# A two-layer transformer kernel: banks and order of the first layer, its feed-forward stage, and the weights of the second layer

**Profile.** The page is one execution under the profiler, slowest core; times in us unless marked ns, Lnnn a source line. Parts: engine busy times, 40 slices in busy tenths (PEclk is TensorE's granted clock), DMA queues, the critical chain, the costliest instruction groups (busy, mean ns, idle before and its releaser), DMA issues.

```text
span 581.9 us, 12964 instructions
## 1 busy us (share of the span) xinstructions
PE 485.7 (83%) x4245; PEld 365.3 (63%) x4245; DVE 365.0 (63%) x1002; ACT 288.5 (50%) x572; POOL 234.8 (40%) x280
## 2 busy tenths in 40 slices
PE   3788888977989899999999999999999964458770
PEld 2445554533445688888878888888888753436660
DVE  3687777876775576667766677666775447672220
ACT  1355555544346466766667666676666530004220
POOL 1443333432165334553345533455334010036854
PEclk9999999997998799999999999999999995579885
DMA  8500000000120000000000000000000013002322
GB/s 287 227 1 0 0 0 0 0 2 1 41 105 0 2 1 2 2 0 0 0 0 0 0 0 0 0 0 0 0 0 1 1 54 96 0 20 38 43 33 18
DMA packets 10920, 14.17 MB, mean 24 GB/s; under 512 B 913, under 2 KB 9489, under 8 KB 10513
## 3 DMA queue, kind: packets, MB, share of 16 engines
q1 hardware_dynamic: 8080, 11.71, 5.7%
q0 software_dynamic: 2816, 2.16, 2.9%
HBM read 10.66 MB, written 3.21 MB: 24 GB/s over the span
## 4 chain that ended last, share of the span: by engine, by line
PE 62%; issue 12%; DVE 11%; ACT 7%; POOL 3%; DMA 3%; SPq 0%; ACTq 0%; DVEq 0%; POOLq 0%
PE PS L311 11%; PE PS L561 7%; PE PS L532 5%; PE PS L643 4%; PE PS L571 3%; PE PS L347 3%; ACT qr L898 3%; PE PS L337 3%; PE PS L575 3%; PE PS L572 3%; PE PS L474 3%; PE PS L795 2%; PE PS L744 2%; PE PS L467 2%; POOL out L1764 2%
## 5 line engine op out<-in xcount | busy, mean ns | idle before, releaser
L1646 POOL TENSOR_TENSOR rq<-sse,mhalf 128x8 f32<-128x8 f32 x64 | 104.8, 1637 | 7.9 <-POOL sse L1642 5.7
L1257 DVE TENSOR_REDUCE ss<-sq 128x8 f32<-128x512 f32 x64 | 43.6, 682 | 49.9 <-ACT sq L901 49.8
L1642 POOL TENSOR_TENSOR sse<-ss,epsT 128x8 f32<-128x8 f32 x64 | 18.8, 294 | 131.5 <-DVE ss L1257 131.4
L561 PE MATMUL PS<-Va,EX 128*128 128x65 f32 x512 | 66.1, 278 | 3.2 <-issue 1.9
L561 PEld LDWEIGHTS PS<-Va,EX 128*128 128x128 f32 x512 | 63.5, 195 | 6.9 <-issue 3.4
L929 ACT ACTIVATE EX<-PS 128x512 f32<-128x512 f32 x64 | 36.5, 597 | 46.2 <-PE PS L537 45.8
L898 ACT ACTIVATE qr<-PS 128x512 f32<-128x512 f32 x64 | 38.9, 608 | 33.5 <-PE PS L575 33.5
L1026 ACT ACTIVATE gB<-PS,P 128x256 f32<-128x256 f32 x32 | 13.4, 470 | 70.3 <-PE PS L783 70.1
L1272 DVE TENSOR_REDUCE mnP<-PS 128x4 bf16<-128x512 f32 x64 | 42.4, 686 | 4.9 <-PE PS L618 2.2
L311 PE MATMUL PS<-K,qn 128*128 128x128 f32 x256 | 40.0, 279 | 5.8 <-ACT sq L901 4.0
L1265 DVE TENSOR_TENSOR qn<-qr,rq 128x512 f32<-128x512 f32 x64 | 42.3, 682 | 0.0
(11 more groups left out here) (213 smaller groups left out, 1094.5 us busy)
## 6 DMA issues: line engine op xcount, KB each, us to landing
FC<-in_fc SPq DMA_DIRECT2D x2, 2048.0 KB, 10.9
FC<-in_wqkv SPq DMA_DIRECT2D x1, 1536.0 KB, 7.9
rows<-R SPq DMA_DIRECT2D x1, 1088.0 KB, 5.4
out<-X SPq DMA_DIRECT2D x1, 1024.0 KB, 5.1
X<-in_x SPq DMA_DIRECT2D x1, 896.0 KB, 7.4
W<-in_w SPq DMA_DIRECT2D x2, 256.0 KB, 7.9
Wout<-in_wout SPq DMA_DIRECT2D x1, 512.0 KB, 8.9
B2S<-in_b2s SPq DMA_DIRECT2D x1, 512.0 KB, 9.7
```

Of the source, the lines that this page charges most:

```text
L561: mm = nc.tensor.matmul(PS[:, 5 + g % 2, w * i:w * i + w], EX[:, GH * g + i, :], Va[:, head1(g, i), :], start=True, stop=True)
L1257: V.tensor_reduce(ss[:, j, :], sq[:, j % 2, :].rearrange("p (h d) -> p h d", d=HD1), AX.X, ALU.add)\
L1646: Q.tensor_tensor(o, ve, mhalf[:, 0:w], ALU.pow).then_inc(s_out, 1)
```

**Starting point.**

| | value |
|---|---|
| median of 3 runs | 583.9 us (583.25 to 586.3) |
| profiled execution: its time, its span | 583.93 us, 581.9 us |
| TensorE (PE) busy | 485.7 us, 83% |
| VectorE (DVE) busy | 365.0 us, 63% |
| ScalarE (ACT) busy | 288.5 us, 50% |
| GpSimd (POOL) busy | 234.8 us, 40% |
| chain that ended last | PE 62%, issue 12%, DVE 11%, ACT 7%, POOL 3%, DMA 3% |
| mean granted TensorE clock | 0.93 of full speed |

**Task.**

```python
# layer 0
ada = (c @ W_ada + b_ada)[:, None, :]
shift1, scale1, gate1, shift2, scale2, gate2 = jnp.split(ada, 6, axis=-1)
h = _layernorm(x) * (1.0 + scale1) + shift1          # x: (16, 128, 128)
Q = (h @ Wq + bq).reshape(B, N, NHEAD, HEAD_DIM)     # K and V likewise; 16 heads of 8
scores = jnp.einsum('bqhd,bkhd->bhqk', Q, K) / np.sqrt(HEAD_DIM)
attn = jax.nn.softmax(scores, axis=-1)
attn_out = jnp.einsum('bhqk,bkhd->bqhd', attn, V).reshape(B, N, D_MODEL)
x = x + gate1 * (attn_out @ Wo + bo)
h = _layernorm(x) * (1.0 + scale2) + shift2
x = x + gate2 * (gelu(h @ W1 + b1) @ W2 + b2)        # 128 -> 512 -> 128
# layer 1
h = _ln(x, ln1_g, ln1_b) + silu(t) @ W_ada.T + b_ada
qkv = (h @ Wqkv.T).reshape(b, n, 3, H, HD)           # 16 heads of 64
q, k = _ln(q, qn_g, qn_b), _ln(k, kn_g, kn_b)        # per head
x = x + softmax(q @ k.T / sqrt(HD)) @ v @ Wout.T
gate = jax.nn.softmax(tok @ Wgate.T, axis=-1)        # tok: the 2048 rows, 8 experts
vals, idx = jax.lax.top_k(gate.T, bs // E)           # 256 rows for each expert
y = (gelu(_ln(tok[idx]) @ fc1s + b1s) @ fc2s + b2s) * vals
tok = tok.at[idx].add(y)
```

**Change tried.** In the first layer's step the turned maxima go to bank 0 instead of bank 4, and their copy comes ahead of the copy of the values on ScalarE; `scoresT0` takes over the wait for that copy; `turn_o0` and `bias_o0` move from the end of a step to the middle and the start of the next; `project_v0` goes ahead of `project_o0`, and `scores0(n, 0)` ahead of `values0(b, 0)`. The last step of TensorE is written out and interleaved with groups 0 and 1 of the feed-forward stage. Between the layers, the second item's input is turned in bank 6, the first item's queries and keys in banks 7, 6, 5 and 2, products are issued in pairs, and `norm1(2)` and `stats1(3)` change places with other work. The sums, centring and splitting of the second layer's weights go into the steps 2 to 10 of the first layer; the lower parts are made by GpSimd instead of VectorE. The diff is cut to its core and moved left by eight columns; its parts stand in the order TensorE, ScalarE, VectorE, GpSimd.

```diff
 SB = (5, 2)
+FB = (5, 2)
+TB = (7, 6, 5, 2)
...
     def turn_max0(n):
         pe.wait_ge(S["a_m"], n * 2 + 2)
-        if later(n):
-            pe.wait_ge(S["a_oT"], n * 1)
-        nc.tensor.matmul(PS[:, 4, 0:128], mnP[:, :], identb[:, :], start=True, stop=True)\
+        nc.tensor.matmul(PS[:, 0, 0:128], mnP[:, :], identb[:, :], start=True, stop=True)\
             .then_inc(S["a_mT"], 1)
...
     def add_max0(b):
-        pe.wait_ge(S["a_mTs"], b * 1 + 1)
         for i in range(GH):
             for g in range(NG):
                 mm = nc.tensor.matmul(PS[:, g, 128 * i:128 * i + 128], selb[quarter(g), i, :],
...
     def scoresT0(b):
+        pe.wait_ge(S["a_mTs"], b * 1 + 1)
         pe.wait_ge(S["a_kT"], b * 1 + 1)
         pe.wait_ge(S["a_qm"], b * 1 + 1)
         for g in range(NG):
...
             scoresT0(b)
+        if tail2:
+            turn_o0(u)
+        if attn:
             add_max0(b)
+        if scored:
+            project_v0(n)
         if tail2:
             project_o0(u)
-        if scored:
-            project_v0(n)
         if front:
             turn_x0(f)
         if tail2:
             turn_a0(u)
-        if attn:
-            values0(b, 0)
         if scored:
             scores0(n, 0)
         if attn:
+            values0(b, 0)
             values0(b, 1)
             values0(b, 2)
         if scored:
...
             project_q0(f)
-        if tail:
-            turn_o0(t)
...
     front_ff(0)
-    step0(B - 1, True, False, False, True, True)
+    scoresT0(B - 1)
+    turn_o0(B - 3)
+    add_max0(B - 1)
+    project_o0(B - 3)
     pe.wait_ge(ld_w2, 64)
+    hidden_ff(0, 0)
+    turn_a0(B - 3)
+    values0(B - 1, 0)
+    values0(B - 1, 1)
+    values0(B - 1, 2)
+    hidden_ff(0, 1)
+    values_back(B - 2)
+    values0(B - 1, 3)
+    turn_o0(B - 2)
+    front_ff(1)
+    hidden_ff(0, 2)
     project_o0(B - 2)
-    hidden_ff(0, 0)
+    out_ff(0, 0)
     turn_a0(B - 2)
+    hidden_ff(0, 3)
     values_back(B - 1)
-    hidden_ff(0, 1)
+    out_ff(0, 1)
+    hidden_ff(1, 0)
     turn_o0(B - 1)
-    front_ff(1)
+    out_ff(0, 2)
+    hidden_ff(1, 1)
     project_o0(B - 1)
-    hidden_ff(0, 2)
+    out_ff(0, 3)
     turn_a0(B - 1)
-    hidden_ff(0, 3)
-    for n in range(1, NB - 1):
-        for c in range(FC0):
-            out_ff(n - 1, c)
-            hidden_ff(n, c)
-        front_ff(n + 1)
-        tail_ff(n - 1)
...
-    def turn_x1(m):
+    hidden_ff(1, 2)
+    front_ff(2)
+    hidden_ff(1, 3)
+    tail_ff(0)
+    for c in range(FC0):
+        out_ff(1, c)
+        hidden_ff(2, c)
+    front_ff(3)
+    tail_ff(1)
+
+    def turn_x1(m, at=3):
         pe.wait_ge(S["c_xn"], m * 1 + 1)
         if later_than(m, 1):
             pe.wait_ge(S["c_v"], m * 2 - 2)
         elif m:
-            pe.wait_ge(S["c_sq"], m * 4)
-        transposed(PS[:, 3, 0:128], xn[:, :]).then_inc(S["c_xT"], 1)
+            pe.wait_ge(S["b_hT"], B // 4)
+        transposed(PS[:, at, 0:128], xn[:, :]).then_inc(S["c_xT"], 1)
...
-    def turn1(n, j, front1):
+    def turn1(n, j, front1, at=None):
...
         pe.wait_ge(S["c_qn"], n * 4 + j + 1)
-        if j < 2:
+        if at is not None:
+            pe.wait_ge(*((S["a_x1"], B), (S["c_hT"], 2), (S["b_g"], FC0 * NB - 1), (S["b_g"], FC0 * NB))[j])
+        elif j < 2:
             if front1:
                 pe.wait_ge(S["c_sq"], n * 4 + 7 + j)
         else:
             pe.wait_ge(S["c_qkT"], n * 4 + j - 1)
         for i in range(4):
-            mm = transposed(PS[:, 4 - j % 2, 128 * i:128 * i + 128], qn[:, j, 128 * i:128 * i + 128])
...
-    def value_proj1(n, j):
-        pe.wait_ge(S["c_qkT"], n * 4 + j + 3)
+    def value_proj1(n, j, first=False):
+        if first:
+            pe.wait_ge(S["c_sq"], n * 4 + 7 + j)
+        else:
+            pe.wait_ge(S["c_qkT"], n * 4 + j + 3)
         if j == 0:
             pe.wait_ge(S["c_hv"], n * 1 + 1)
         split_product(bank(4 - j), hv, 2 * H1 * HD1 + 512 * j).then_inc(S["c_vp"], 1)
...
     turn_x1(0)
-    for c in range(FC0):
-        out_ff(NB - 2, c)
-        hidden_ff(NB - 1, c)
-        pe.wait_ge(pre_wl, c + 3)
-        project1(0, c)
+    for h in range(2):
+        for c in (2 * h, 2 * h + 1):
+            out_ff(NB - 2, c)
+            hidden_ff(NB - 1, c)
+        for j in (2 * h, 2 * h + 1):
+            pe.wait_ge(pre_wl, j + 3)
+            project1(0, j)
+    turn_x1(1, 6)
     tail_ff(NB - 2)
-    turn_x1(1)
-    for c in range(FC0):
-        out_ff(NB - 1, c)
-        project1(1, c)
-    for j in range(4):
-        turn1(0, j, True)
+    for h in range(2):
+        out_ff(NB - 1, 2 * h)
+        out_ff(NB - 1, 2 * h + 1)
+        turn1(0, 2 * h, True, TB[2 * h])
+        turn1(0, 2 * h + 1, True, TB[2 * h + 1])
+        project1(1, 2 * h)
+        project1(1, 2 * h + 1)
     tail_ff(NB - 1)
+    pe.wait_ge(S["c_qkT"], 4)
     scores1(0, 0)
-    value_proj1(0, 0)
-    value_proj1(0, 1)
+    value_proj1(0, 0, True)
+    value_proj1(0, 1, True)
     scores1(0, 1)
     pe.wait_ge(S["b_x2"], NB)
     step1(0, True, True, True, False)
...
-    def step0(b, attn, scored, front, tail):
-        n, f, t = b + 1, b + 2, b - 1
+    def step0(b, attn, scored, front, tail2):
+        n, f, u = b + 1, b + 2, b - 2
...
         def copy_max0():
             act.wait_ge(S["a_mT"], n * 1 + 1)
-            nc.scalar.activation(mnT[:, :], PS[:, 4, 0:128], ACT.Copy).then_inc(S["a_mTs"], 1)
+            nc.scalar.activation(mnT[:, :], PS[:, 0, 0:128], ACT.Copy).then_inc(S["a_mTs"], 1)
...
+        if tail2:
+            bias_o0()
         if attn:
             exps(0)
             exps(1)
...
             copy_v0()
+            copy_max0()
         if attn:
             copy_values()
-        if scored:
-            copy_max0()
         if front:
             copy_qT()
-        if tail:
-            bias_o0()
...
     step0(0, True, True, True, False)
-    with act.Fori(1, B - 2) as b:
+    step0(1, True, True, True, False)
+    def upper_weights(i):
+        j = PIECES[i]
+        if j < 4:
+            act.wait_ge(pre_wcs, j + 1)
+        nc.scalar.activation(WqkvR[:, 512 * j:512 * j + 512], Wqkv1[:, 512 * j:512 * j + 512], ACT.Copy)\
+            .then_inc(pre_wr, 1)
+
+    with act.Fori(2, 4) as b:
+        step0(b, True, True, True, True)
+    act.wait_ge(ld_w1, 16)
+    for i in range(6):
+        step0(4 + i, True, True, True, True)
+        upper_weights(i)
+    with act.Fori(10, B - 2) as b:
         step0(b, True, True, True, True)
     step0(B - 2, True, True, False, True)
     step0(B - 1, True, False, False, True)
...
-    def turned(n, j):
+    def turned(n, j, at=None):
         act.wait_ge(S["c_T"], n * 4 + j + 1)
         if later(n):
             act.wait_ge(S["c_sT"], n * NG)
...
-    def upper_weights(i):
...
     gelu(0, 0)
     step0(B, False, False, False, True)
     gelu(0, 1)
-    act.wait_ge(ld_w1, 16)
-    upper_weights(0)
-    upper_weights(1)
     gelu(0, 2)
-    upper_weights(2)
     gelu(0, 3)
-    upper_weights(3)
-    for c in range(FC0):
+    gelu(1, 0)
+    step0(B + 1, False, False, False, True)
+    for c in range(1, FC0):
         gelu(1, c)
-        if c < 2:
-            upper_weights(4 + c)
     for c in range(FC0):
         gelu(2, c)
-    for c in range(FC0):
-        gelu(B // 4 - 1, c)
-        squares(0, c)
-    for j in range(4):
-        squares(1, j)
-    for j in range(4):
-        turned(0, j)
+    for h in range(2):
+        gelu(B // 4 - 1, 2 * h)
+        gelu(B // 4 - 1, 2 * h + 1)
+        squares(0, 2 * h)
+        squares(0, 2 * h + 1)
+    for h in range(2):
+        turned(0, 2 * h, TB[2 * h])
+        turned(0, 2 * h + 1, TB[2 * h + 1])
+        squares(1, 2 * h)
+        squares(1, 2 * h + 1)
     copy_v(0, 0)
     copy_v(0, 1)
     step1(0, True, True, True, False)
...
+    step0(2, True, True, True, True, True, True)
     dve.wait_ge(ld_w1, 16)
     weight_sums(0)
-    with dve.Fori(2, B - 4) as b:
+    step0(3, True, True, True, True, True, True)
+    weight_sums(1)
+    dve.wait_ge(pre_wc, 2)
+    V.tensor_scalar_mul(wmean[:, :], wmean[:, :], 1.0 / HD1).then_inc(pre_wc, 1)
+    with dve.Fori(4, B - 4) as b:
         step0(b, True, True, True, True, True, True)
     step0(B - 4, True, True, True, False, True, True)
...
-    def hidden1(m):
+    def hidden1(m, at=3):
...
-        V.tensor_scalar(h2[:, 0, :], PS[:, 3, 0:128], p("ln1_g"), shT[:, bass.ds(m, 1)],
+        V.tensor_scalar(h2[:, 0, :], PS[:, at, 0:128], p("ln1_g"), shT[:, bass.ds(m, 1)],
                         ALU.mult, ALU.add).then_inc(S["c_hr"], 1)
-        V.tensor_scalar(hT[:, :], PS[:, 3, 0:128], p("ln1_g"), shT[:, bass.ds(m, 1)],
+        V.tensor_scalar(hT[:, :], PS[:, at, 0:128], p("ln1_g"), shT[:, bass.ds(m, 1)],
                         ALU.mult, ALU.add).then_inc(S["c_hf"], 1)
...
-    def lower_weights(i):
...
     stats_ff(0)
     step0(B - 3, True, True, False, False, True, True)
     norm_ff(0)
     step0(B - 2, True, False, False, False, True, True)
     shift_ff(0)
```

(110 more changed lines are left out.)

**After the run.** New time over old: 0.9703, so faster.

The changed kernel took 569.39 us (median), beside 584.98 us for the kernel before; the ratio is 0.9703, with a 95% interval of 0.9667 to 0.9738, so 15 to 19 us less. The profiled execution took 568.96 us, with a span of 567.2 us. First the head of its page: busy time by engine, and the granted TensorE clock in 40 slices.

What follows compares the result with a forecast made beforehand. TensorE was taken as the engine the program waits for, with a ring through VectorE and ScalarE limiting the first layer's loop. Terms: 3 + 6 + 3.5 + 3.5 - 1 = 15 us less, so 569 us, range 562 to 577.

Steps and rivals of the forecast that it cites:

- The step of the first layer: First layer's loop: freeing the turned maximum of its wait wins 0.2 us net in about 14 steps, 3 us.
- The first stretch: Between the layers, 124.0 to 142.4 us: eight feed-forward matmuls placed into 9.5 us of TensorE room win 6 us.
- The weights: Preparation of the second layer's weights, moved from between the layers into slack of the first layer's loop: may cost 1 us.
- The second and third stretch: Between the layers, 170 to 180 and 190 to 200 us: room of 4.9 and 5.0 us, 3.5 us won in each.
- The third stretch's reason: 190 to 200 us: TensorE waits 2.61 us for xn behind the last statistics, which now come later; 3.5 us won.
- The second stretch's reason: 170 to 180 us: the earlier turn of the second item's input removes a 2.05 us wait for h; 3.5 us won.
- The clock: Between the layers: TensorE's clock falls where it idles; 12.37 us busy at clock 0.72 is worth 8.9 at full clock.
- The way to slower: First layer's loop: the new order adds 0.9 us to each of 14 steps, 12.6 us, giving 590 us; slower 0.04.

**Why the prediction was right in its number, and wrong in steps of its sum.**

- **The sum.** It was 3 us for the first layer's step, 6 and twice 3.5 us for three stretches between the layers, less 1 us for the weights, 15 us in all: 569 us. Measured were 584.98 to 569.39 us, ratio 0.9703 (0.9667 to 0.9738). That the number came out is partly luck: two errors of the sum cover each other, and the gains in the changed stretches of the traces come to 19.4 us, of which a late start and a slower experts' part, both outside the reasoning, took 4.7 back.
- **The main cause.** The largest single part by the whole times is the one that was entered as a cost: the weights' preparation left the stretch between the layers, where TensorE waited for VectorE and VectorE was held up by this work. With the preparation of the second layer's weights moved into the first layer's loop and nothing else, the kernel took 577.08 us, 0.9872 of before. With the new step of the first layer as well it took 574.88 us (0.9847). The order in the second half of the stretch between the layers gives the rest: the changed kernel with the old order in the first half took 569.17 us, 5.7 us less, and its stretch from the first feed-forward sum to the first sum of layer two was 9.4 us shorter (55.8 against 65.2).
- **The step of the first layer: right, a little over.** Forecast were 3 us from freeing the turned maximum of its wait for the values' copy. With that part alone the kernel took 581.94 us (0.9955, 2.6 us), and 13 steps took 87.5 us instead of 89.3, 1.8 us less.
- **The first stretch, 124 to 142 us: size right, reason wrong.** This is the step that failed. The prediction read TensorE's idle time and its clock of 0.72 as room to be filled with eight products of the feed-forward stage, worth 6 us. The stretch to the first feed-forward sum did lose 6.0 us (32.2 to 26.2). But with those products back at their old places it took 26.5 us, and the kernel 569.17 us. The room was a wait for VectorE: it ran 1.39 us of weight sums, and its normalising took 2.71 instead of 1.10 us while GpSimd centred the weights. With this work in the loop instead, the last item's sum started 5.0 us earlier; with products fed to TensorE in its waits, 0.2 us. Of the 5.0 us, 3.2 are shown to be VectorE's wait; the last 1.8 fall where the clock was low both before and with the fed products (135.4 to 138.8 us), so there the low clock may have its part.
- **The weights: wrong sign.** Forecast was a cost of 1 us in the loop and nothing back between the layers; measured were 7.5 us won. GpSimd's operations of 1.0 to 1.3 us and ScalarE's of 0.64 us fitted the loop's slack. Of the 7.5 us the traces place 5.0 in the first stretch. There the sum stayed right by luck: the 6 us were credited to the moved products and were in truth the moved weights', for which nothing had been entered, and in whole times 5 us forecast for both together stand beside 7.5 measured.
- **The second and third stretch: under-sized, and only half explained.** Forecast were 7 us, from an earlier turn of the second item's input and later statistics. The second half's new order gave 5.7 us in the whole time (574.88 to 569.17) and 9.4 us in its own stretch of the traces. The third stretch's reason held: with the statistics put back the wait of 2.76 us and the low clock were back, and from the fourth feed-forward sum to layer two's first sum it took 5.8 us more (32.7 against 26.9). The turns of queries and keys, which the sum did not price, count there too: put back behind the projections they brought a wait of 1.76 us, a low clock and 2.7 us (29.6 against 26.9). The whole times of these two kernels (569.78 and 566.99 us) hide it, since their traces had the early start and the faster experts' part. The second stretch's reason failed: with the early turn of the second item's input taken back the kernel took 569.09 us, and layer two's first sum came 0.5 us later. The 5.9 us won between the first and the fourth sum (34.9 to 29.0) come from none of the three pieces (with each put back the stretch took 27.6 to 28.6 us, beside 28.0), and about 1.6 of them are a fall of the clock; which of the rest (pairs of products, the order of the gates and scalings on VectorE, the banks) gives most was not tried and stays open.
- **The clock: right as a price, not everywhere.** The prediction valued each wait with the clock behind it. Products put into the waits of the kernel before gave 5.3 us (578.85 us, 0.9909), all of it behind the second and third wait. This is a part of the gains above, not one beside them. The Trainium skill ("TensorE: Matmul & The Clock Gate", Terms) puts the penalty at the throttled time times the share of pulses withheld. By that rule, an estimate, the 10.2, 6.8 and 6.8 us at 1.2 GHz before would cost 12 us, and all but 3.4 us of them, which the fed kernel no longer had, 10 us. Measured were 5.3 us: behind the second and third wait 2.7 and 3.0 us beside 3.4 each by the rule, and 0.2 us in the first stretch, where other engines set the pace. There the runs do not agree, and the measurement decides.
- **The way to slower: did not come.** Turning o0 and adding its bias inside the ring was feared to add 0.9 us a step; a step in the middle of the loop took 0.19 us less (6.73 against 6.92).

**What to carry to other kernels.**

Idle time of TensorE is not room by itself: read what ends the wait, and take work from the engine named there before putting work into the gap. Side work of GpSimd belongs where VectorE's copies and normalisings are not on the chain, since beside it the same normalisings took 2.5 times as long here (2.71 against 1.10 us). Where a wait is followed by a low granted clock, price both: behind waits of 2.05 and 2.61 us the clock cost another 2.7 and 3.0 us, and feeding the engine in the wait tells how much of it comes back. And read an effect of a few us from marks around its own stretch: here a piece worth 2.4 us did not show in the whole time.

**What the runs showed of the hardware.**

- **VectorE beside GpSimd.** Four normalisings took 2.71 us next to GpSimd's centring and 1.10 us without it. In the changed kernel's loop the same happens in six steps, beside GpSimd's masking of K, and harmlessly (with the weights in the loop 13 steps took 87.4 us, without them 87.5). One normalising took 1.22 us instead of 0.35:

```profile
76.17 1.22 DVE L1090 TENSOR_SCALAR xn<-X,mv,rstd 128x128 f32 x1
...
76.26 1.04 POOL L1679 TENSOR_TENSOR Km<-kb,K 128x512 bf16<-128x512 bf16 x1 [1.70 <-DVE kb L1105]
```

In the kernel before the two overlap as well, but the masking starts 0.18 us behind the normalising instead of 0.09, and it is not slowed:

```profile
74.59 0.35 DVE L1057 TENSOR_SCALAR xn<-X,mv,rstd 128x128 f32 x1
...
74.77 1.07 POOL L1657 TENSOR_TENSOR Km<-kb,K 128x512 bf16<-128x512 bf16 x1 [3.32 <-DVE kb L1072]
```

The Trainium skill ("SBUF — State Buffer", Who interferes with whom) has a port pair that VectorE and GpSimd lock for a whole instruction, `tensor_scalar` among the operations that can ask for it; whoever issues first has it. By that rule a normalising that comes second cannot end before GpSimd's operation. The trace agrees with that for the end (76.17 + 1.22 is 77.39, beside 77.30 for the masking's), and the kernel before for a normalising that comes first. Which of the two had issued first in the slow case is not shown: their recorded starts are only 0.09 us apart, the normalising's ahead.

- **A fall of the clock is not tied to one length of wait.** TensorE's wait of 2.05 us for h is the same in four kernels. In the traces of the kernel before and of the one with step and weights changed, the clock was at 1.2 GHz behind it for 6.8 and 3.4 us; in those with only the step or only the weights changed it stayed at 2.4 GHz. And with the queries' and keys' turns put back, a wait of only 1.76 us was followed by 3.4 us at 1.2 GHz (172.8 to 176.4 us).
- **A slow start that comes and goes.** In three of the seven traces with the new step (the changed kernel, and the changed kernel with the early turn or the first half of the seam's order taken back) the third maxima start at 32.0 to 32.6 us, in four at 29.7 to 29.9. In the late ones TensorE's products run at half pace until about 31 or 32 us, in the others until about 23; eight score products took 2.09 us at 28.34, and 1.14 us in the kernel before at 26.99:

```profile
28.34 2.09 PE L337 MATMUL PS<-Qm,kT 32*128 32x512 f32 x8
```

```profile
26.99 1.14 PE L337 MATMUL PS<-Qm,kT 32*128 32x512 f32 x8
```

The granted clock in the windows of both reads 1.00 there, so it does not show this. What decides it is open; it moves a single execution by 2 to 3 us, as much as some of the pieces tested. The same three traces have the longest experts' part, at the lowest mean clock: 107.7 to 108.5 us at 0.70 to 0.72, against 105.8 to 106.2 us at 0.73 to 0.75 in the other four, with the same code.
